# Attention slots in another order of work, with the kernel's end written out

**Trace summary.** One profiled execution on the slowest core, in us unless ns is written; L12 is line 12 of the kernel. 1 busy time (PEld: TensorE's weight loads), 2 busy tenths in 40 slices (PEclk: granted clock), 3 DMA queues, 4 the chain that ended last, 5 costly groups with the idle time before them and its releaser, 6 DMA issues.

```text
span 1338.1 us, 18652 instructions
## 1 busy us (share of the span) xinstructions
PE 1239.4 (93%) x6464; PEld 928.0 (69%) x6464; DVE 968.5 (72%) x1770; ACT 749.7 (56%) x1478; POOL 675.1 (50%) x535
## 2 busy tenths in 40 slices
PE   6997899999999988998998999999998999999995
PEld 5875677767777764444465547888887888888874
DVE  4785898998998997898657765655554675666676
ACT  5479898988998883332132235554544445444441
POOL 4128988888988870222741126543343553333331
PEclk9999899999999999998999999999998999999999
DMA  6004100122210015002300103212121222111110
GB/s 184 9 26 156 57 24 25 41 87 88 88 72 1 1 50 140 16 9 85 130 22 16 40 24 102 80 63 79 64 78 49 71 81 70 63 64 63 48 48 32
DMA packets 37213, 81.92 MB, mean 61 GB/s; under 512 B 3808, under 2 KB 8160, under 8 KB 35200
## 3 DMA queue, kind: packets, MB, share of 16 engines
q1 hardware_dynamic: 37120, 80.72, 18.4%
HBM read 74.35 MB, written 6.36 MB: 60 GB/s over the span
## 4 chain that ended last, share of the span: by engine, by line
PE 67%; DVE 19%; issue 5%; ACT 5%; POOL 2%; DMA 1%; DVEq 0%; SPq 0%; POOLq 0%; ACTq 0%
PE psum L545 10%; PE psum L547 10%; PE psum L546 10%; PE psum L620 7%; PE psum L634 6%; DVE arena L1750 4%; PE psum L980 4%; PE psum L658 4%; ACT arena L1033 3%; PE psum L645 3%; PE psum L745 2%; PE psum L999 2%; DVE lnst L1654 1%; PE psum L729 1%; DMA arena<-win 1%
## 5 line engine op out<-in xcount | busy, mean ns | idle before, releaser
L1471 POOL TENSOR_TENSOR arena<-arena 128x1024 f32<-128x1024 f32 x128 | 300.5, 2369 | 46.3 <-DVE arena L1750 46.1
L1407 POOL TENSOR_TENSOR w_split<-arena,w_split 128x512 fp32r<-128x512 f32 x128 | 168.2, 1334 | 282.0 <-ACT w_split L1033 282.0
L1750 DVE TENSOR_TENSOR_SCAN arena<-psum,arena 128x512 f32<-128x512 f32 x256 | 292.2, 1203 | 16.6 <-ACT psum L1033 16.6
L620 PEld LDWEIGHTS psum<-prm,arena 128*128 128x128 f32 x1024 | 118.6, 142 | 112.4 <-issue 64.2
L1033 ACT ACTIVATE psum<-arena,amat 128x508 f32<-128x508 f32 x256 | 173.4, 709 | 31.3 <-DVE arena L1750 30.2
L620 PE MATMUL psum<-prm,arena 128*128 128x128 f32 x1024 | 148.8, 279 | 39.3 <-DVE arena L1750 35.7
L1033 ACT ACTIVATE arena<-psum,ssmC 128x256 f32<-128x256 f32 x448 | 177.4, 483 | 11.9 <-PE psum L620 11.9
L1033 ACT ACTIVATE arena<-arena 128x512 f32<-128x512 f32 (+2 forms) x86 | 64.1, 749 | 210.1 <-DVE arena L2042 209.2
L1033 ACT ACTIVATE arena<-psum,prm 128x512 f32<-128x512 f32 (+1 forms) x130 | 91.2, 708 | 151.1 <-PE psum L547 72.6
L634 PE MATMUL psum<-prm,arena 128*128 128x128 f32 x1024 | 135.5, 275 | 0.1
L634 PEld LDWEIGHTS psum<-prm,arena 128*128 128x128 f32 x1024 | 118.2, 142 | 0.4 <-ACT arena L1033 0.3
(11 more groups left out here) (230 smaller groups left out, 2545.9 us busy)
## 6 DMA issues: line engine op xcount, KB each, us to landing
arena<-wq SPq DMA_DIRECT2D x64, 256.0 KB, 2.6
arena<-wo SPq DMA_DIRECT2D x64, 256.0 KB, 2.8
arena<-bc_scratch SPq DMA_DIRECT2D x8, 1024.0 KB, 5.0
arena<-win SPq DMA_DIRECT2D x16, 256.0 KB, 4.6
v_keep<-row SPq DMA_DIRECT2D x16, 256.0 KB, 2.1
arena<-v_keep SPq DMA_DIRECT2D x1, 4096.0 KB, 12.7
arena<-xT SPq DMA_DIRECT2D x8, 256.0 KB, 7.1
x_tok<-wv SPq DMA_DIRECT2D x1, 2048.0 KB, 7.5
```

The costliest lines, as they stand in the source:

```text
L620: last = nc.tensor.transpose(hT[:, c, b % 2, e, :], hst[:, (2 * k + e) % 4, b * L:(b + 1) * L], ident)
L1407: gp.tensor_tensor(out_, whole, hi.bitcast(F32), ALU.subtract).then_inc(done, 1)
L1471: gp.tensor_tensor(bu[:, i % 4, :, :], dtu[:, (2 * j + e) % 4, :].unsqueeze(1).to_broadcast([P, NG, HT]), Brep[:, q * NG:(q + 1) * NG, :], ...
L1750: v.tensor_tensor_scan(hst[:, i % 4, :], decay_bank(i), bu[:, (k // NG * 2 + e) % 4, k % NG, :], 0.0, ALU.mult, ALU.add).then_inc(S.scan_d ...
```

**Starting point.**

- time, median of 3 runs: 1337.68 us (1336.43 to 1338.46)
- the profiled execution: 1339.86 us, span 1338.1 us
- granted TensorE clock, mean: 0.982
- busy, share of the span: PE 93%, DVE 72%, ACT 56%, POOL 50%
- chain that ended last: PE 67%, DVE 19%, issue 5%, ACT 5%, POOL 2%

**Computes.**

```python
x = _layernorm(x + _L0_attn_ref(x, ...), axis=-1)                # state space layer
x = _layernorm(x + _L0_xattn_ref(x, ctx_4096, ctx_4096), axis=-1) # autocorrelation
x = _layernorm(x + _L0_ffn_ref(x, ...), axis=-1)
x = _layernorm(x + _L1_attn_ref(x, ...), axis=-1)
x = _layernorm(x + _L1_xattn_ref(x, ctx_4096, ...), axis=-1)      # stage 4
x = _layernorm(x + _L1_ffn_ref(x, ...), axis=-1)                  # stage 5

def _L1_xattn_ref(query, kv, Wq, bq, Wkv, bkv, Wo, bo):
    # HID 512, NHEAD 32, NKV 8, HDIM 128, G 4; 8 sequences of 128 tokens
    q = (query @ Wq + bq).reshape(B, L, NKV, G, HDIM)
    k_, v_ = jnp.split(kv @ Wkv + bkv, 2, axis=-1)
    ...
    scores = jnp.einsum('blkgd,bmkd->bkglm', q, k) * scale
    attn = jax.nn.softmax(scores, axis=-1)
    o = jnp.einsum('bkglm,bmkd->blkgd', attn, v).reshape(B, L, NHEAD * HDIM)
    return o @ Wo + bo

def _L1_ffn_ref(x, route_w, A, Bw):
    logits = jnp.einsum('bsd,ed->bse', x, route_w)
    topk_v, topk_idx = jax.lax.top_k(logits, 1)
    route_weight = jax.nn.one_hot(topk_idx[..., 0], E, dtype=logits.dtype) * topk_v
    h = jnp.einsum('bsd,erd->bser', x, A)
    wh = route_weight[..., None] * h
    return jnp.einsum('bser,eor->bso', wh, Bw) * SCALING
```

**Modification.** The slots keep their work but not its order. TensorE now does the scores of s, the transposes of s-1, the query quarter, the routed step, the value product of s-1 (before s-2) and the output of s-2 (before s-4); in slots 60 to 63, which have no query, the output comes ahead of the value product. In slot 28 the four turns use one bank and are dealt out among the four heads of the output product of slot 26. The first half's layer norm moves to slots 30 to 33. For the second half the residual x and its bias are added to the output bank by a product with the identity (in the output product of unit 14), so VectorE takes the layer norm straight from PSUM. The eight extra slots give way to a written list in which the routed layer's four sequences overlap. Weights of the output are split two slots earlier, and their loads are asked for two slots earlier as well.

```diff
+TURNING = 28
...
-            at = s - (2 * NKV * HB + 1)
-            return [(HB + at - k, k, ((at % 2), 2, 3, 4 + at - k)[k]) for k in (3, 2, 1, 0) if 0 <= at - k < HB]
-
-        SLOTS = 2 * NKV * HB + 8
+            return []
+
+        def route_at(b):
+
+            return bank[1 if b > HB and b % 2 else 2][:, 0:136]
+
+        SLOTS = 2 * NKV * HB
+        DRAIN = SLOTS - HB
 
...
-            AHEAD = 6
+            AHEAD = 4
...
+                if h and b:
+                    pe.wait_ge(S.x4_lo, gb)
+                elif b >= 2:
                     pe.wait_ge(S.x4_lo, gb - 1)
...
+            def logits_of(b):
+                pe.wait_ge(S.ra_in, 32)
+                pe.wait_ge(S.xT_sb, 2 * B + b + 1)
+                if b > HB:
+                    pe.wait_ge(S.r_wh, b - 1)
+                elif b >= 1:
+                    pe.wait_ge(S.r_wh, b)
+                for k in range(KD):
+                    last = mm(route_at(b), x5T[:, b % 2, k, :], ra_sb[:, k, :], start=(k == 0), stop=(k == KD - 1))
+                last.then_inc(S.r_ps, 1)
...
+            def turn_probs(s):
+                pe.wait_ge(S.p_norm, s)
+                if s >= 2:
+                    pe.wait_ge(S.p_rest, s - 1)
+                for rb, step, bk in routed_at(s - 1):
+                    pe.wait_ge((S.xT_sb, S.r_wh, S.whT_done, S.x_sum)[step],
+                               (2 * B + rb + 1, rb + 1, rb + 1, lnc(5, rb))[step])
+                for j in range(GQ):
+                    last = nc.tensor.transpose(bank[2][:, j * P:(j + 1) * P], pn[:, j * P:(j + 1) * P], ident)
+                last.then_inc(S.t_ps, 1)
+
+            def weigh_values(r):
+                pe.wait_ge(S.vs_lo, r + 1)
+                pe.wait_ge(S.p_rest, r + 1)
+                if r >= 1:
+                    pe.wait_ge(S.o_sb, r)
+                mm3(bank[3][:, :], [vsl[:, e, r % 2, :] for e in range(2)],
+                    [p_hi[:, r % 2, :], p_lo[:, r % 2, :]], start=True, stop=True).then_inc(S.av_ps, 1)
+
+            def attn_out(r):
+                rv, rb = r // HB, r % HB
+                pe.wait_ge(S.o_sb, r + 1)
+                if rv == NKV:
+                    pe.wait_ge(S.x_sum, lnc(4, rb))
+                for j in range(GQ):
+                    pe.wait_ge(S.wo_lo, rv * GQ + j + 1)
+                    last = mm3(bank[4 + rb][:, :], [osp[:, e, r % 3, j * P:(j + 1) * P] for e in range(2)],
+                               [wos[:, e, (rv * GQ + j) % 8, :] for e in range(2)],
+                               start=(rv % NKV == 0 and j == 0), stop=(rv % NKV == NKV - 1 and j == GQ - 1))
+                    if j == GQ - 1:
+                        last.then_inc(S.op_ps, 1)
+                    elif r == TURNING - 2:
+                        turn_half(1, j + 1, 0)
+                if rv == NU - 2:
+                    pe.wait_ge(S.xbias, 2 * B + HB + rb + 1)
+                    mm(bank[4 + rb][:, :], ident, x_tok[:, HB + rb, :], start=False, stop=False)
...
-                        last = mm3(bank[4 + rb][:, :], [osp[:, e, r % 3, j * P:(j + 1) * P] for e in range(2)],
-                                   [wos[:, e, (rv * GQ + j) % 8, :] for e in range(2)],
-                                   start=(rv % NKV == 0 and j == 0), stop=(rv % NKV == NKV - 1 and j == GQ - 1))
-                    last.then_inc(S.op_ps, 1)
                 for rb, step, bk in routed_at(s):
-                    if rb < HB:
-                        pe.wait_ge(S.p_rest, s)
-                    elif rb == HB and step == 0:
-                        pe.wait_ge(S.p_rest, NU * HB)
-                        pe.wait_ge(S.o_sb, NU * HB)
-                    routed(rb, step, bk)
+                    pe.wait_ge(S.p_rest, s)
+                    if step == 0:
+                        turn_routed(rb, bk)
+                    elif step == 1:
+                        logits_of(rb)
+                    elif step == 2:
+                        turn_wh(rb, bk)
+                    else:
+                        routed_out(rb, bk)
+                if s >= DRAIN:
+                    attn_out(s - 2)
+                if s >= 1:
+                    weigh_values(s - 1)
+                if s == TURNING:
+                    query(v + 1, b)
+                elif 2 <= s < DRAIN:
+                    attn_out(s - 2)
+
+            turn_probs(SLOTS)
+            attn_out(SLOTS - 2)
+            weigh_values(SLOTS - 1)
+            turn_routed(HB, 0)
+            attn_out(SLOTS - 1)
+            pe.wait_ge(S.p_rest, SLOTS)
+            logits_of(HB)
+            turn_routed(HB + 1, 3)
+            turn_routed(HB + 2, 0)
+            logits_of(HB + 1)
+            turn_wh(HB, 3)
+            routed_out(HB, 4)
+            pe.wait_ge(S.xT_sb, 2 * B + HB + 3)
+            turn_routed(HB + 3, 0)
+            logits_of(HB + 2)
+            turn_wh(HB + 1, 3)
+            logits_of(HB + 3)
+            routed_out(HB + 1, 5)
+            turn_wh(HB + 2, 3)
+            routed_out(HB + 2, 6)
+            turn_wh(HB + 3, 3)
+            routed_out(HB + 3, 7)
...
             for s in range(SLOTS):
                 v, b = s // HB, s % HB
-                if s < NU * HB:
-                    act.wait_ge(S.p_es, s + 1)
-                    av(pe_[:, s % 2, :], pe_[:, s % 2, :], ACT.Exp, scale=SQ).then_inc(S.p_exp, 1)
-                    if s == (NKV - 1) * HB:
-                        for i in range(HB):
-                            turned_half(1, i, (2, 0)[i % 2])
+                if s >= 1:
+                    probs_high(s - 1)
+                act.wait_ge(S.p_es, s + 1)
+                av(pe_[:, s % 2, :], pe_[:, s % 2, :], ACT.Exp, scale=SQ).then_inc(S.p_exp, 1)
+                if s == TURNING:
+                    for i in range(HB):
+                        turned_half(1, i, 0)
+                    split_o(s + 2)
+                elif s < DRAIN:
                     query_out(v + 1, b)
                     split_q((v + 1) * GQ + b + 3)
-                    split_o(s)
-                if 1 <= s <= NU * HB:
-                    r = s - 1
-                    act.wait_ge(S.t_ps, r + 1)
-                    if r >= 2:
-                        act.wait_ge(S.av_ps, r - 1)
-                    av(p_hi[:, r % 2, :], bank[2][:, :], ACT.Identity).then_inc(S.t_sb, 1)
-                if 2 <= s < NU * HB + 2:
-                    r = s - 2
-                    rv, rb = r // HB, r % HB
-                    act.wait_ge(S.av_ps, r + 1)
-                    if r >= 3:
-                        act.wait_ge(S.op_ps, r - 2)
-
-                    av(osp[:, 0, r % 3, :], bank[3][:, :], ACT.Identity,
-                       bias=pc("bv")[:, rv % NKV:rv % NKV + 1]).then_inc(S.o_hi, 1)
-                if s < 2:
-                    act.wait_ge(S.val_in, 32)
-                    act.wait_ge(S.d_out, B)
+                    split_o(s + 2)
+                for rb, step, bk in routed_at(s):
+                    if step == 0:
+                        turned_routed(rb, bk)
+                    elif step == 2:
+                        turned_wh(rb, bk)
                 value_high(s)
-                for rb, step, bk in routed_at(s):
-                    if step in (0, 2):
-                        routed(rb, step, bk)
+                if s >= 1:
+                    outs_high(s - 1)
+                if s == TURNING:
+                    query_out(v + 1, b)
+                    split_q((v + 1) * GQ + b + 3)
+                if DRAIN <= s < SLOTS - 2:
+                    split_o(s + 2)
+            probs_high(SLOTS - 1)
+            outs_high(SLOTS - 1)
+            turned_routed(HB, 0)
+            turned_routed(HB + 1, 3)
+            turned_routed(HB + 2, 0)
+            turned_wh(HB, 3)
+            turned_routed(HB + 3, 0)
+            turned_wh(HB + 1, 3)
+            turned_wh(HB + 2, 3)
+            turned_wh(HB + 3, 3)
...
+            def attn_ln_a(b):
+
+                dve.wait_ge(S.op_ps, NU * HB - B + b + 1)
+                link(v.bn_stats(lnst[:, b, :], bank[b][:, :]))
+                link(v.bn_aggr(lnmv[:, b, :], lnst[:, b, :]))
+                v.tensor_scalar(lnve[:, b:b + 1], lnmv[:, b, 1:2], 1e-5, None, ALU.add).then_inc(S.ln_ve, 1)
+
+            def attn_ln_b(b):
+                dve.wait_ge(S.ln_rs, lnc(4, b))
+                v.tensor_scalar(x_tok[:, b, :], bank[b][:, :], lnmv[:, b, 0:1], lnrs[:, b:b + 1],
+                                ALU.subtract, ALU.mult).then_inc(S.x_done, 1)
+
+            def routed_ln_a(b):
+
+                dve.wait_ge(S.rf_ps, b + 1)
+                link(v.tensor_tensor(x_tok[:, b, :], x_tok[:, b, :], bank[b][:, :], ALU.add))
+                link(v.bn_stats(lnst[:, b, :], x_tok[:, b, :]))
+                link(v.bn_aggr(lnmv[:, b, :], lnst[:, b, :]))
+                v.tensor_scalar(lnve[:, b:b + 1], lnmv[:, b, 1:2], 1e-5, None, ALU.add).then_inc(S.ln_ve, 1)
 
             for b in range(1, HB):
                 x_rest(0, b, b % 2)
             network_ln(1)
```

(143 more changed lines are left out.)

42 lines of the change are left out of this document (7 added, 35 removed).

**Estimate beforehand.** The prediction took TensorE to set the time in the attention slots, with four places that count: 4.4 + 2.0 - 2.4 - 4.8 = -0.8 us, so 1336.9 us, between 1331 and 1342.5.

**Outcome.** The kernel now needs 0.62% more time.

The kernel got slower: 1346.91 us (median of nine runs, 1344.42 to 1350.86) against 1337.32 us, a ratio of 1.0062 with a 95% interval of 1.0044 to 1.0080. The span of the profiled execution is 1346.2 us against 1338.1 us.

What follows compares the result with a forecast made beforehand.

Steps and rivals of the forecast that it cites:

- another order of the same work changes nothing in the attention slots: Attention slots: TensorE is busy almost throughout, about 7.9 us a slot, so reordering the same work gains nothing there.
- The layer norm of the first half: Four first-half attention slots: the value product waits for the probabilities' low part behind the norm, 1.1 us each, 4.4 us lost.
- The turns: Slot 28: some 3.1 us of waits left, an even chance that the clock holds, 2.4 us gained.
- two cases: Slot 28: the clock holds or falls again, with even chances; its fall before was worth 2.6 us.
- The residual by matmul: Second half's output products: about 1.0 us more on TensorE each; two of four fall into full slots, 2.0 us lost.
- the two others: Two of the four residual products, about 1.0 us each, fall into the drain, where shorter slots make up for them.
- The written end: Last scores to last VectorE operation: 37.4 us instead of 42.2, routed chains overlapping and residual sums gone, 4.8 us gained.

**Why the prediction was wrong.**

I forecast 1336.9 us, 0.8 us faster; the kernel took 1346.91 against 1337.32 us, 0.62% slower (0.44% to 0.80%). Two losses make the outcome, and the larger was missing from the sum. In this part a slot's number counts the 64 slots of the attention from 0; the lag is the number of slots by which the output product stands behind its scores, two in the changed kernel and four before.

- **The work that came forward (not in the sum; the step that failed, and the main cause).** The prediction held that another order of the same work changes nothing in the attention slots, as TensorE sets their time, and that only four places count: the turns, the first half's norm, the residual product and the end. The first slots were a fifth. With the shorter lags, two output products of 2.7 us and a value product of 0.7 us, 6.2 us of TensorE, left the end of the kernel and went into its first attention slots. There TensorE was the limit: the first four slots grew from 18.8 to 26.2 us, by 7.4 us. Beside the work, the transposes wait 1.54 us in slot 1 and the value product 0.56 us in slot 2, and a wait of 1.04 us behind slot 3 is gone. I counted what the end gained from having less work and left out what the start paid for it. The end gained nothing from having two output products less, since TensorE waits there for VectorE's chain of norms and routing. With the lag of the output product put back to four slots, the first four slots fell by 5.2 us, and the stretch from the last scores to VectorE's last operation took 38.3 us against 38.9, although it then held 5.5 us more of TensorE's work. (That kernel as a whole took 1373.6 us: a value product's parts have only three buffers, and its slots around norms and routed steps waited for them.) With a lag of three slots these buffers were free in time, the first slots took 2.4 us less, the end 1.3 us less with one more output product in it, and the kernel took 1344.8 us. The other 2.2 us of the start stayed with the value product and the transposes at their new places, and were not put back.

- **The layer norm of the first half (forecast 4.4 us lost, measured 5.0).** The step said that the value product, now in the same slot as the transposes, would wait for the low part of the probabilities behind the norm. It did: four slots took 8.8 us instead of 7.55. With the norm one slot later and behind the softmax, in VectorE's own wait, and nothing else moved but its root on GpSimd, this cost fell from 5.0 to 1.7 us and the kernel took 1341.0 us, within 0.3% of the kernel before. So it was mostly the norm's place in VectorE's list and not VectorE's load. The same norm moved by one slot but left behind the value product's low part brought 2.0 us.

- **The turns (forecast 2.4 us gained, measured 2.7).** The forecast was a mean of two cases: 0.9 us if the clock fell, 3.5 us if it held. (Half of each makes 2.2, not 2.4.) The clock held, and the gain was 2.7 and not 3.5 us, with 3.5 us of waits left out of 4.0 instead of 3.1; that the number came so close is in part luck. With the turns in one go instead of dealt out among the output product's heads the slot took 17.9 us instead of 13.7, with the granted clock at 0.50 behind them. With a lag of three slots the turns waited no longer than in the changed kernel, and yet the clock fell and the slot took 15.7 us: dealing them out is not enough by itself, and 2 us of this gain hang on the clock. It held in all four kernels profiled with the turns dealt out and a lag of two slots, and fell in the two with a longer lag; whether the lag or chance did that is open.

- **The residual by matmul (forecast 2.0 us lost in two full slots, measured 2.0 from slot 56 to 59, of which 1.7 us went when the product was taken out).** The step that the two others would be made up for by shorter slots at the drain failed: those slots lost 0.9 us. With the residual back on VectorE the kernel's slots were 3.4 us shorter and its end 2.1 us longer: the trade lost 1.3 us.

- **The written end (forecast 4.8 us gained, measured 3.2).** By the figure just given, 2.1 of these 3.2 us hang on the residual sums being gone from VectorE. In the new list TensorE is idle for 2.28 us before the first turn and 2.19 us before the first transpose of the weighted part; behind the second wait the granted clock dropped to 0.50, and a router product took 1.73 us instead of 1.09. A walk through the list at full clock misses that. How much of the missing 1.6 us it makes is not shown: with a lag of four slots the clock stayed at 1.00 where this kernel waits, and the end still took 38.3 us.

With the measured sizes the terms that I did name add up to +2.1 us; the start adds 7.4 us, and the rest (0.8 us in slots 4 to 27, -1.3 us in the routed slots, -0.9 us ahead of the attention) makes it 8.1 us. The 0.03 us by which each plain slot grew, 7.51 to 7.55 us with the same work in another order, was not tested. The prediction put a slot at 7.9 us of TensorE; the slots before take 7.56 us in the mean and a plain one 7.51; this entered no term.

The last step of the norm, put behind the softmax, took 1.49 us where GpSimd's subtraction of the weights ran beside it, and 0.55 us at its place in the changed kernel. The Trainium skill, in "SBUF — State Buffer", section "SBUF: two separate sides", says that VectorE, in a mode that uses two ports or with two inputs from SBUF, and GpSimd share a pair of ports, which the one that starts first holds for a whole instruction, so that the other is blocked and not merely slowed. These two durations agree with it; no run here takes that overlap away alone.

**What to carry to other kernels.**

A shorter lag in a software pipeline moves work from the drain (its end) to the fill (its start), so price both: where the fill runs on the limiting engine and the drain waits for another one, the shorter lag loses nearly all of what it moves. When an operation is brought forward, ask what its operands now stand behind on their engine; a norm that was harmless behind the last work of a slot holds up whatever wants VectorE next. And before a lag is lengthened, count the buffers between the two steps.

**What the hardware showed that I had not expected.**

Nearly the same waits of the turns left the granted clock at 1.00 in the changed kernel (1.90, 0.81 and 0.80 us) and at 0.50 for 5 us in the kernel with the output product three slots back (1.90, 0.80 and 0.23 us), a difference of 2.0 us in one slot. Even one and the same wait did both: behind the 2.28 us before the first turn of the written end the clock stayed at 1.00 in the changed kernel, and in the kernel with the norm in VectorE's wait, whose end is the same, it fell to a mean of 0.59 over 4 us. More work at the kernel's end did not lengthen it: with TensorE busy for 9.71 us of 10 the granted clock stayed at 1.00, where in the changed kernel a wait of 2.19 us had been followed by 0.50.
